# Graph attention with a mixture of experts: the expert weights are split during attention, the second layer norm gets four buffers, and loops are written out

## What was changed

The host joins both expert weights into one array of 105 pieces of 128 x 158 (the last is not used). In each attention step the sync engine loads one piece, GpSimd writes its high and low half in F16, and the sync engine stores both to `w_dram`. In `mix` GpSimd no longer splits; ScalarE issues four loads of 2 MB from `w_dram` after its part of gating, and TensorE waits for them before the experts. The second layer norm keeps four row buffers instead of two and prepares four chunks ahead; one semaphore counts the turn and the store of a buffer. The hardware loops (`Fori`) of `project` and of the projection and gating in `mix`, and GpSimd's in `attend`, are written out.

```diff
+ROWS = 4
+EXPERT = KT * HID + MT * D
+W_PIECE = -(-E * EXPERT // (CHUNKS * H))
 def by_twos(eng, body):
-    with eng.Fori(0, CHUNKS // 2) as two:
+    for two in range(CHUNKS // 2):
...
     def high(self, a, c, i):
+        r = c % self.buffers
         a.wait_ge(self.s["xn"], c * 2 + 2)
-        a.wait_ge(self.turned_in[i], (c - i) * 8 + 16)
-        if self.rows_stored:
-            a.wait_ge(self.rows_stored[i], (c - i) * 8 + 16)
-        a.activation(self.xh[:, i], self.xn[:, i], ACT.Copy).then_inc(self.s["xh"], 1)
+        a.wait_ge(self.turned_in[r], self.landings * (c // self.buffers + 1))
+        a.activation(self.xh[:, r], self.xn[:, i], ACT.Copy).then_inc(self.s["xh"], 1)
...
-def over_ahead(eng, prepare, use):
+def over_ahead(eng, prepare, use, ahead=2):
+    for c in range(ahead):
         for part in prepare:
-            part(c, i)
...
+            part(c, c % 2)
+    for c in range(CHUNKS):
+        n = c + ahead
+        use(c, c % 2, [lambda part=part: part(n, n % 2) for part in prepare] if n < CHUNKS else [])
...
 # attend, sync engine, in each step
+                    sp.wait_ge(w_halves, s * 2 + 2)
+                    sp.dma_start(w_dram[:, :, bass.ds(s * W_PIECE, W_PIECE)], w16[:, :, :]).then_inc(w_stored, 16)
+                    load_weights(s + 1)
...
 # attend, GpSimd
+            def halve_weights(s):
+                g.wait_ge(w_in, 16 * (s + 1))
+                if s:
+                    g.wait_ge(w_stored, 16 * s)
+                g.tensor_copy(w16[:, HI, :], w32[:, :]).then_inc(w_halves, 1)
+                g.wait_ge(w_halves, s * 2 + 1)
+                g.tensor_tensor(w16[:, LO, :], w32[:, :], w16[:, HI, :], ALU.subtract).then_inc(w_halves, 1)
-            over_pairs(g, pair_of_steps)
+            for s in range(CHUNKS * H):
+                for group in POOL_GROUPS:
+                    low_half(s, group)
+                halve_weights(s)
+                scale_out(s)
...
 # mix, GpSimd
-            def split(e, u, nth):
-                g.wait_ge(stage_in[u], 32 * (nth + 1))
-                g.tensor_tensor(w1[:, HI, e], stage1[:, u], one[:, :].unsqueeze(2).to_broadcast([P, KT, HID]), ALU.mult)
-                g.tensor_tensor(w2[:, HI, e], stage2[:, u], one[:, :].unsqueeze(2).to_broadcast([P, MT, D]), ALU.mult).then_inc(w_hi, 1)
-                g.wait_ge(w_hi, e + 1)
-                g.tensor_tensor(w1[:, LO, e], stage1[:, u], w1[:, HI, e], ALU.subtract)
-                g.tensor_tensor(w2[:, LO, e], stage2[:, u], w2[:, HI, e], ALU.subtract).then_inc(w_split, 1)
...
 # mix, ScalarE
-            over_ahead(a, (lambda c, i: normal.high(a, c, i),), relu_high)
+            over_ahead(a, (lambda c, i: normal.high(a, c, i),), relu_high, ROWS)
+            for w, first in ((w1, 0), (w2, E * KT * HID)):
+                for part in (HI, LO):
+                    a.dma_start(w[:, part].rearrange("p e k n -> p (e k n)"),
+                                w_dram[:, part, first:first + E * KT * HID]).then_inc(w_loaded, 16)
...
 # mix, TensorE, before the experts
-            pe.wait_ge(w_split, E)
+            pe.wait_ge(w_loaded, 64)
```

More of the change, by code:

```diff
@@ L88, with __init__ @@
 class Normalise:
-    def __init__(self, sems, turned_in, src, stats, xT, half, small, rows_stored=None):
+    def __init__(self, sems, turned_in, src, stats, xT, half, small, landings=16):
         self.s, self.turned_in, self.src, self.stats, self.xT = sems, turned_in, src, stats, xT
@@ L96, in __init__ @@
         self.moments, self.std, self.rstd, self.work = small
-        self.rows_stored = rows_stored
+        self.landings, self.buffers = landings, len(turned_in)
     def moments_of(self, v, loaded):
@@ L102, in moments_of @@
             v.wait_ge(sem, 16)
-            with v.Fori(first, end) as c:
+            for c in range(first, end):
                 for u in range(2):
@@ L154, in low @@
     def low(self, v, c, i):
+        r = c % self.buffers
         v.wait_ge(self.s["xh"], c + 1)
-        v.tensor_tensor(self.xl[:, i], self.xn[:, i], self.xh[:, i], ALU.subtract).then_inc(self.s["xl"], 1)
+        v.tensor_tensor(self.xl[:, r], self.xn[:, i], self.xh[:, r], ALU.subtract).then_inc(self.s["xl"], 1)
     def turn(self, sp, c, i):
+        r = c % self.buffers
         sp.wait_ge(self.s["xl"], c + 3)
         sp.dma_start_transpose(self.xT[:, bass.ds(c * 2, 2)].rearrange("p t a k n -> p (t a k) n"),
-                               self.rows[:, i].rearrange("p u a d -> p (u a d)")).then_inc(self.turned_in[i], 16)
+                               self.rows[:, r].rearrange("p u a d -> p (u a d)")).then_inc(self.turned_in[r], 16)
@@ L163, in begin, with wait_all @@
     def begin(self, sp):
-        for i in range(2):
-            sp.sem_inc(self.turned_in[i], 16)
+        for turned in self.turned_in:
+            sp.sem_inc(turned, self.landings)
     def wait_turned(self, pe, c, i):
-        pe.wait_ge(self.turned_in[i], (c - i) * 8 + 32)
+        pe.wait_ge(self.turned_in[c % self.buffers], self.landings * (c // self.buffers + 2))
+    def wait_all(self, engine):
+        for r, turned in enumerate(self.turned_in):
+            engine.wait_ge(turned, self.landings * (1 + len(range(r, CHUNKS, self.buffers))))
@@ L171 @@
 TURNS = (CHUNKS - 3) // 2
 assert TURNS + 3 == H and all(2 * (2 * two + 4) * H >= TILES * (two + 1) for two in range(TURNS))
-def over_ahead(eng, prepare, use):
-    def whole(c, i):
+def over_ahead(eng, prepare, use, ahead=2):
+    for c in range(ahead):
         for part in prepare:
-            part(c, i)
[L181 to L188, removed]
+            part(c, c % 2)
+    for c in range(CHUNKS):
+        n = c + ahead
+        use(c, c % 2, [lambda part=part: part(n, n % 2) for part in prepare] if n < CHUNKS else [])
@@ L265, in _ @@
                 normal.turn(sp, c, c)
-            with sp.Fori(0, TURNS) as two:
+            for two in range(TURNS):
                 for i in range(2):
@@ L363, in _, with attend @@
             project_chunk(CHUNKS - 1, 0)
-def attend(nc, adj, adj_t, eye, q_dram, K, K2, V, spare, att_dram):
+def attend(nc, adj, adj_t, eye, q_dram, K, K2, V, spare, att_dram, w_all, w_dram):
     with ExitStack() as ctx:
@@ L397, in attend @@
         lift = sb("lift", [P, 1], F32)
+        w32 = sb("w32", [P, W_PIECE], F32)
+        w16 = sb("w16", [P, 2, W_PIECE], F16)
         scores = ps("scores", [P, 2, 4 * C], F32)
@@ L407, in attend @@
         diag_done = sem("diag_done")
+        w_in, w_halves, w_stored = sem("w_in"), sem("w_halves"), sem("w_stored")
         ring_full, ring_free = sem("ring_full"), sem("ring_free")
@@ L476, in _, with load_weights @@
             load_stage(H)
+            def load_weights(s):
+                sp.dma_start(w32[:, :], w_all[s]).then_inc(w_in, 16)
+            load_weights(0)
             def pair_of_steps(step, c, pair, parity, nxt, last):
@@ L506, in _ @@
             sp.wait_ge(stage_in, 32 * ((CHUNKS - 1) * H + 1))
+            sp.wait_ge(w_in, 16 * (CHUNKS * H + 1))
+            sp.wait_ge(w_stored, 16 * CHUNKS * H)
         @block.gpsimd
@@ L517, in low_half, with scale_out @@
                                 ALU.subtract).then_inc(pool_lo_done, 1)
[L519 to L531, removed]
+            def scale_out(s):
+                u = s % 2
+                o = out_sb[:, u]
+                g.wait_ge(out_copied, s + 3)
+                g.wait_ge(stored, (s - u) * 8 + 16)
+                g.tensor_tensor(o[:, :, 0:DK], o[:, :, 0:DK], o[:, :, DK + 1:VW], ALU.add).then_inc(att_sum, 1)
+                g.wait_ge(att_sum, s + 1)
+                g.wait_ge(inv_done, s + 1)
+                g.tensor_tensor(att[:, :, u * DK:(u + 1) * DK], o[:, :, 0:DK],
+                                inv[:, u, :].unsqueeze(2).to_broadcast([P, 2, DK]), ALU.mult).then_inc(att_done, 1)
+            def halve_weights(s):
[5 more added lines that the diff above has]
+                g.tensor_tensor(w16[:, LO, :], w32[:, :], w16[:, HI, :], ALU.subtract).then_inc(w_halves, 1)
             g.sem_inc(att_done, 2)
             g.sem_inc(pool_lo_done, 2)
-            over_pairs(g, pair_of_steps)
+            for s in range(CHUNKS * H):
[3 more added lines that the diff above has]
+                scale_out(s)
         @block.vector
@@ L792, in _, with mix @@
             written_out(pair_of_steps)
-def mix(nc, x, att_dram, xn_dram, y_dram, table_values, w_o, gw1, gb1, gw2, gb2, we1, be1, we2, be2, eye, before, out):
+def mix(nc, x, att_dram, xn_dram, y_dram, table_values, w_o, gw1, gb1, gw2, gb2, w_dram, be1, be2, eye, before, out):
     with ExitStack() as ctx:
@@ L825, in mix @@
         work = sb("work1", [P, 5, TILES], F32)
-        one = sb("one", [P, 1], F32)
         hid = sb("hid", [P, 2, MT * C], F32)
@@ L846, in mix @@
         xn = flat[:, 0:4 * D].rearrange("p (i u d) -> p i u d", i=2, u=2)
-        rows = flat[:, 4 * D:8 * D].bitcast(F16).rearrange("p (i u a d) -> p i u a d", i=2, u=2, a=2)
```

(58 more changed lines are left out.)

## The computation

```python
# x: 3327 x 256, adj: 3327 x 3327 of 0 and 1; 8 heads of 64; 8 experts, 2 per node, hidden 512
def gnn(x, adj, Wks, Wqs, Wvs, Wo):
    adj = maximum(adj, eye(n))
    keys, queries, values = (einsum('nj,hjk->hnk', x, W) for W in (Wks, Wqs, Wvs))
    atts = einsum('hqk,hmk->hqm', queries, keys) / 64 ** 0.5
    atts = softmax(atts - 1e16 * (1.0 - adj)[None], axis=-1)
    return einsum('hqm,hmk,hko->qo', atts, values, Wo)

def ffn(xf, gw1, gb1, gw2, gb2, we1, be1, we2, be2):
    gate = softmax(relu(xf @ gw1 + gb1) @ gw2 + gb2)
    top_w, top_idx = top_k(gate, 2)
    combine = zeros.at[rows, top_idx].add(softmax(top_w))
    for e in range(8):
        y = gelu(xf @ we1[e] + be1[e], approximate=False) @ we2[e] + be2[e]
        out = out + combine[:, e:e + 1] * y
    return out

x = x + gnn(layernorm(x), adj, ...)
x = x + ffn(layernorm(x), ...)
```

## Baseline

| what | value |
|---|---|
| time, median of 3 runs | 2380.11 us (2379.12 to 2381.13) |
| profiled execution | 2379.3 us, span 2377.6 us |
| busy PE, DVE, ACT, POOL | 89%, 81%, 74%, 31% |
| window 240 to 1850 us (attention) | PE 1597.79, DVE 1476.84, ACT 1443.05, POOL 458.00 us busy of 1610; granted clock 1.00 |
| window 1980 to 2000 us (output projection) | PE 14.18, DVE 16.53, ACT 7.58, POOL 18.30 us busy of 20; granted clock 0.91 |
| window 2040 to 2060 us (gating) | PE 11.13, DVE 9.79, ACT 10.57, POOL 0.00 us busy of 20; granted clock 0.50 |
| window 2100 to 2120 us (routing) | PE 0.89, DVE 17.95 us busy of 20; DMA at 1 GB/s |
| load of an attention tile (hid<-att_dram), 256 KB | 2.8 us to landing, then 0.63 us on ACT for its high half |

### Profiler output for the unedited kernel

How to read it: one execution, slowest core, us unless ns; L and a number is a source line. 1 busy time by engine, 2 the same in 40 slices (tenths; PEclk the granted TensorE clock), 3 DMA queues, 4 the chain that set the end, 5 groups by cost and what they waited for, 6 DMA issues and landing times. The chain is left out here.

```text
span 2377.6 us, 63082 instructions
## 1 busy us (share of the span) xinstructions
PE 2109.2 (89%) x23837; PEld 1718.9 (72%) x23838; DVE 1920.0 (81%) x4444; ACT 1769.1 (74%) x2572; POOL 725.4 (31%) x614
## 2 busy tenths in 40 slices
PE   3959999999999999999999999999999956517993
PEld 2636888888888888888888888888878844416882
DVE  4638999999999999999999999999999938573444
ACT  2447989898998989898998989898998843403441
POOL 3002223232322223232222323222232339105771
PEclk9978999999999999999999999999999979558997
DMA  5772233323333333332333233332332145405666
GB/s 138 177 211 64 77 97 82 99 80 86 97 84 91 83 90 85 96 91 75 99 82 98 79 87 97 84 91 79 95 83 53 29 165 182 121 0 112 152 147 212
DMA packets 190092, 240.82 MB, mean 101 GB/s; under 512 B 78752, under 2 KB 146080, under 8 KB 189600
## 3 DMA queue, kind: packets, MB, share of 16 engines
q1 hardware_dynamic: 177488, 207.87, 32.8%
q0 software_dynamic: 8832, 26.22, 3.7%
q10 hardware_dynamic: 3536, 3.41, 0.4%
HBM read 141.09 MB, written 29.49 MB: 72 GB/s over the span
## 5 line engine op out<-in xcount | busy, mean ns | idle before, releaser
L648 ACT ACTIVATE prob<-scores 128x768 f32<-128x768 f32 (+1 forms) x832 | 726.4, 873 | 41.3 <-PE scores L721 26.1
L719 PE MATMUL scores<-Q,K 128*128 128x256 f16 x2704 | 737.9, 273 | 0.2 <-ACT prob_hl L650 0.2
L720 PE MATMUL scores<-Q,K 128*128 128x256 f16 x2704 | 737.6, 273 | 0.0
L650 ACT ACTIVATE prob_hl<-scores 128x768 f16<-128x768 f32 (+1 forms) x832 | 730.0, 877 | 0.0
L562 DVE TENSOR_TENSOR prob_hl<-prob,prob_hl 128x768 f16<-128x768 f32 (+1 forms) x624 | 651.9, 1045 | 59.9 <-ACT prob_hl L650 59.9
L735 PE MATMUL outp<-V,prob_hl 128*128 128x129 f16 x5408 | 586.8, 222 | 3.8 <-DVE prob_hl L562 2.1
L737 PE MATMUL outp<-V,prob_hl 128*128 128x65 f16 x5408 | 563.9, 194 | 0.0
L549 DVE CUSTOM_DVE_ANT_0 ring<-ring,mask 128x512 f32<-128x512 f32 (+1 forms) x784 | 499.0, 672 | 64.2 <-PE ring L698 58.0
L735 PEld LDWEIGHTS outp<-V,prob_hl 128*128 128x128 f16 x5408 | 487.9, 97 | 39.2 <-POOL prob_hl L516 9.5
L698 PE MATMUL ring<-K,Q 128*128 128x512 f16 (+1 forms) x1456 | 476.9, 370 | 39.2 <-ACTq L665 24.5
L737 PEld LDWEIGHTS outp<-V,prob_hl 128*128 128x128 f16 x5408 | 483.2, 98 | 7.1
(11 more groups left out here) (181 smaller groups left out, 1960.0 us busy)
## 6 DMA issues: line engine op xcount, KB each, us to landing
K<-K SPq DMA_DIRECT2D x104, 416.0 KB, 4.0
stage<-in_adj SPq DMA_DIRECT2D x97, 416.0 KB, 3.3
stage<-in_adj_t SPq DMA_DIRECT2D x97, 416.0 KB, 4.3
stage<-in_we POOLq DMA_DIRECT2D x16, 512.0 KB, 5.1
q_dram<-qk SPq DMA_DIRECT2D x52, 128.0 KB, 2.4
K<-qk SPq DMA_DIRECT2D x52, 128.0 KB, 2.5
Q<-q_dram SPq DMA_DIRECT2D x104, 64.0 KB, 3.3
att_dram<-att SPq DMA_DIRECT2D x52, 128.0 KB, 2.2
```

What stands on the lines that cost most here:

```text
L648: a.activation(prob[:, g % 2, 0:cols], scores[:, g % 2, 0:cols], ACT.Exp)
L650: a.activation(prob_hl[:, g % 2, HI, 0:cols], scores[:, g % 2, 0:cols], ACT.Exp).then_inc(probs_done, 1)
L719: pe.matmul(o, K[:, h, t * P:(t + 1) * P], Q[:, parity, h, :], start=True, stop=False)
L720: pe.matmul(o, K2[:, u, t * P:(t + 1) * P], Q2[:, u, :], start=False, stop=False)
```

## Expected

The prediction took DVE's subtractions, slowed by GpSimd's splits, to set the output projection, with PE the limit once the splits moved out. Savings of 25 + 4 + 2 - 4 = 27 us gave about 2353 us, range 2333 to 2372 us.

## Measured

Faster: a run takes 1.4% less time than it did.

The changed kernel took 2348.53 us (median of 4 runs, 2344.93 to 2349.99) against 2380.62 us before; the ratio is 0.986, interval 0.9843 to 0.9878. That is 32.1 us faster. The forecast was 2353 us, between 2333 and 2372 us.

The account below looks back on a forecast made before the run.

Parts of the forecast that it names:

- VectorE sets the projection at 3.5 us a tile: Output projection before the change: DVE's subtractions feed PE and release attention loads, setting some 3.5 us a tile.
- about 25 us would go: Output projection: moving the split out shortens the stage to 55 to 62 us, less a slowed start, saving 25 us.
- a subtraction takes 4.33 us: Output projection: each tile's DVE subtraction takes 0.69 us when GpSimd rests, 4.33 us when it splits a weight.
- PE would be the limit at 2.1 to 2.4 us a tile: Output projection after the change: PE needs 2.09 us a tile at full clock; the stage takes 55 to 62 us.
- the ring of loads: Output projection: two buffers of attention rows, 2.8 us landing, 0.63 us ACT, 0.69 us DVE; about as long as PE.
- Four row buffers, forecast at 4 us: Gating: four buffers gain little, 4 us, as only 3.8 of ACT's 20.9 us wait go to a store.
- The written-out loops, forecast at 2 us: Loops written out in place of hardware loops: taken to save 2 us.
- The charge of 4 us: Attention, 104 steps: GpSimd's added split, about 0.7 us a step, can stretch DVE's low halves; 4 us lost.
- The 8 MB load before the experts: After gating: the final load of split weights should be hidden in roughly 55 us of routing, when DMA is idle.
- the three mis-sized terms: Four row buffers at 4 us saved, written-out loops at 2 us saved, stretched low halves in attention at 4 us lost.

## Looking back

### Why the prediction was right, and where its terms were off

The main cause of the 32.1 us is that the split passes of GpSimd are gone from the output projection: they had made VectorE's subtractions wait there, and its moments of the layer norm behind it. With the passes replaced by plain writes, the 8 MB of loads kept and only the split's own loop written out besides, the kernel took 2361.94 us in place of 2380.98 us, 19.0 us less, with the subtraction at 687 ns where it had been 1875. The written-out loops alone took off 7.3 us (2373.66 us), with the projection and the moments together unchanged (105.6 against 105.9 us). About 6 us of the change are in neither of the two. They fit the projection, 67.9 us in the changed kernel against 74.4 us with the passes alone removed. The changed kernel also has no weight loads in this stage, and ScalarE waited 32.8 us for attention rows in it against 40.8 us with the passes alone removed, so those loads may be what is left. But the stage seems to vary by some 4 us, and this was not isolated.

- That VectorE sets the projection at 3.5 us a tile and that about 25 us would go: right. The stage fell by 22.1 us and the stretch behind it by 2.9. That the two add up to just 25.0 us is luck, as the stage seems to vary by some 4 us. The forecast had put all 25 us in the tiles; the 2.9 us are two operations of the moments that took 1.32 and 2.15 us beside GpSimd and take about 0.2 us without it.
- That a subtraction takes 4.33 us "when GpSimd splits a weight at the same time": too simple. Beside a pass it mostly took 1.4 to 1.7 us. The five holds over 4 us belong to subtractions that began within 0.4 us of the first pass after GpSimd had reissued its loads (issued the next DMA loads into its buffers), and they lasted over two passes. With the reissues left out (6 of the 8 MB as well) none was over 1.72 us and the mean was 1253 ns; with them back, but bringing 8 KB each in place of 512 KB, the mean was 1880 ns and the time that of before (ratio 0.9996, 0.9986 to 1.0006). So the long holds go with the issues, not with the traffic. It was not only the moment at which a subtraction began: two that began about 1 us into a first pass without reissues took 1.51 and 1.46 us, and one that began 1.1 us into a first pass behind a reissue (in the kernel with the loops alone written out) took 3.21. How the order of the two engines is decided was not tried.
- A rule bears on this. The Trainium skill, "SBUF — State Buffer", section "Who interferes with whom", says that a VectorE instruction with two SBUF inputs contends with a GpSimd instruction that reads SBUF and not with one that only writes, and that the later one waits until the earlier has finished. The runs agree on what contends: 687 ns beside GpSimd's memsets, 1875 ns beside its two-input passes. On how long, the measurement goes further: the wait ran over two passes (4.34 us against 1.91 and 1.90).
- That PE would be the limit at 2.1 to 2.4 us a tile, 55 to 62 us in all: right for the pace (about 2.4 us, PE busy 17.06 of 20 us at the full clock), but that PE is the limit was not shown. From 1945 to 1998 us ScalarE waited 22.3 us for loads of attention rows, so the ring of loads, which the forecast called about as long, may hold the tiles up as well. The forecast was low for the total, which was 67.9 us: PE stood still for 9.1 us before the third tile. The load of that tile was issued at 1934.5 us, after the load of x and after an issue of 7.84 us for a load of tables, and its high half could begin only at 1942.1 us.
- Four row buffers, forecast at 4 us: mis-sized. With two buffers put back in the changed kernel the time was 2349.32 us against 2348.53, and 51.9 against 50.8 us from the last tile to the end of gating. The forecast itself had found only 3.8 of the 20.9 us waiting for a store; the wait of ScalarE for VectorE, 17.2 us of them, was still there with four buffers (18.2 us).
- The written-out loops, forecast at 2 us: mis-sized, 7.3 us with the loops alone written out.
- The charge of 4 us because the split, moved into attention, would stretch VectorE's low halves there: the step that failed. The two passes take 0.80 us a step (forecast: about 0.7), but VectorE's low halves went only from a mean of 1045 to 1050 ns, 3.2 us in all, and attention from 1712.3 to 1710.7 us; with the loops alone written out it took 1711.1 us. GpSimd's passes fell into its wait for the output copy, which shrank from 1031.3 to 939.3 us. Nothing came through to PE that these runs can show.
- The 8 MB load before the experts was hidden, as forecast: DMA was idle by 2080 us and the first expert matmul came at 2123.6. Its four issues still stood before an exponential on ScalarE, and VectorE waited 1.40 us for that in place of 0.51.

Together the three mis-sized terms, which cancel in part, make 6 us (3 too much for the buffers, 5 too little for the loops, 4 charged and not paid), against the 4.5 us by which the time came out under the forecast of 2353 us.

### What to carry to other kernels

Before moving work to a second elementwise engine "for free", compare the duration of the same instruction on the first engine with and without it, and its mean over the stage too: here 0.69 against 4.33 us in two rows of a trace pointed to the cost, and the mean of 1875 ns gave its size. Passes that interfere can be tried in small pieces, in a stage where the second engine waits; here 0.8 us in each of 104 steps cost nothing measurable, where eight splits of some 9 us in a stage bound by the other engine cost 19 us. When an experiment takes away an engine's loads, it takes away that engine's issues too, and its remaining work moves: follow it, as here from the tiles into the moments.

### What was not expected of the hardware

A VectorE subtraction that began beside GpSimd's first pass after two DMA issues was held over two passes, 4.34 us, though most others beside a pass ended after 1.4 to 1.7 us. Operations on 26 elements took up to 2.15 us in place of about 0.2 when passes ran beside them, single-input ones among them (1.81 to 2.10 us). How long GpSimd's split held VectorE up depended on GpSimd's DMA issues: a mean of 1253 ns without 12 of them, 1880 ns with them at 8 KB each. Loads of 6 MB during the projection, at the pace of before, made no difference to the time (ratio 0.9996).
